# A search over score rows: three rounds of counts and one gathered tile instead of four rounds

## The chip, the cores and the metric

The kernel runs on one core of a Trainium2 chip. Its time is device time in microseconds from launch to end; several runs of the same program are given by their median. The profile is of one execution, by the hardware profiler. PE is the matrix engine (TensorE), ACT the scalar engine, DVE the vector engine, POOL the GpSimd engine, SP the engine that issues the transfers.

## The reference

The input is 8 sequences of 512 rows of 128 numbers. Two layers follow each other, each with an attention and an expert part, each behind a layer norm. The change lies in the attention of the second layer: 16 heads of width 8, where each query keeps its 51 largest scores and sets the others to zero before the softmax.

```
scores = jnp.einsum('bhqd,bhkd->bhqk', Q, K) / np.sqrt(d)
k_keep = int(s * (1.0 - SPARSITY))                 # 51 of 512
vals, idx = jax.lax.top_k(scores, k_keep)
sparse = zeros.at[rows, idx].set(vals)             # the others are 0, not -inf
attn = jax.nn.softmax(sparse, axis=-1)
out = jnp.einsum('bhqk,bhkd->bhqd', attn, V)
```

So for every one of the 8 x 16 x 512 = 65536 rows of scores the kernel must find the value of rank 51 exactly.

## The kernel before

The stage is `search_attention`. Its work comes in 32 groups (8 sequences, 4 quads of heads). A group has 16 tiles of 128 query rows by 512 keys: four heads, four blocks of queries. A row of a tile is one partition.

The threshold of a row is found by counting. A first guess comes from the spread of the row's scores (`sd`). ACT counts with a sign activation and an accumulated sum how many scores lie above the guess (L1218, into `se_junk`, the sum into `cs`); POOL turns the count into a better guess `nt` (L1074 to L1083), for eight tiles at a time. There are four rounds of 16 counts. The count of the last round (L1223) also writes the signs, `se_side`. POOL multiplies signs and scores into `se_work` (L1056), so that DVE's eight largest of a row (`se_ext`, L1267) are those just below the threshold; with the count they give the value of rank 51, if the count was no more than 3.6 away from 47.5. Rows that miss are marked in `fail` (L1112). PE sums the marks of a group (L1158) into flags, DVE reads them (L1348) and branches: in a group without a mark the plain path runs; in one with a mark DVE takes the 51 largest of each marked tile out by hand (L1285, L1288: seven maxima and six replacements).

Five groups are under way at once. While group g has its scores computed (PE L1152, copied by DVE L1253), group g - 1 is counted, group g - 2 gets its ranks, and groups g - 3 and g - 4 are masked, exponentiated and multiplied with the values. Each engine has its own program, in which a group is 16 slots (`SLOTS`). In a slot PE does up to two score matmuls, one matmul for a mask (`se_g_p`, L1171), one pair for an exponent (`se_h_p`, L1180 and L1181), and in slots 0, 3, 8 and 12 twelve matmuls with the values (`se_u_p`, L1137 and L1140). DVE turns `se_g_p` into a mask (`se_drop`, L1323), and does maxima and copies in slots 1 to 12; its rank steps (L1368 to L1394) stand between slots 12 and 13. ACT does four counts and one exponential (L1230). `se_g_p` and `se_h_p` have one buffer each, so PE, DVE and ACT go through the slots in step.

The order on each engine is written out by hand and tied by semaphores. `wait(engine, semaphore, value)` holds the whole engine; what is queued behind the wait stands too. On POOL every dependent small instruction waits for its own predecessor (`wait_own`). SP loads queries and keys of the next group (`for_scores`), the stacks for masks and exponents, the values, and the turned statistics.

Of the kernel before, what the change touches and what calls it, by code (L numbers as in the profile page):

```python
# [830 lines left out]
ROUNDS = 4  # L831
# [8 lines left out]
def search_attention(nc, m, a):  # L840
# [13 lines left out]
    with ExitStack() as c:  # L854
# [18 lines left out]
        count = sb("count", [P, 2, TILES])  # L873
# [10 lines left out]
        ext = sb("ext", [P, 2, TILES, 1 + 8])  # L884
        top = sb("top", [P, 7, 8])
        rmax = sb("rmax", [P, 2, TILES])
        pick = sb("pick", [P, 3, TILES, 1 + 8])
        thr = sb("thr", [P, TILES])
# [19 lines left out]
         s_sel, s_sp, s_fl, s_hp, s_gp, s_exp, s_mk, s_pv, s_u, s_f, s_tok, s_pass, s_pass2, s_pass3, s_split2, s_wk) = map(sem, (  # L908
             "load", "init", "ld0", "ld1", "vld0", "vld1", "kl0", "kl1", "st0", "st1", "cu", "cf0", "cf1", "cnt", "big", "nt", "po", "cfin", "du", "df0", "df1", "flag", "fin", "top",
             "sel", "sp", "fl", "hp", "gp", "exp", "mk", "pv", "u", "f", "tok", "pass", "pass2", "pass3", "split", "wk"))  # L910
# [6 lines left out]
        LAG = 1  # L917

# [64 lines left out]
        with nc.Block() as blk:  # L983
            @blk.sync
            def _(sp):
# [18 lines left out]

                for_scores(0, 0)

                def emit(g, r, batch):
                    p = r % 2
                    if not isinstance(g, int) or g + 1 < N:
                        wait(sp, s_cu, TILES * g)  # L1010
                        sp.sem_inc(s_pass3, 1)
                        for_scores(batch(-1), (r + 1) % QUADS)
                    if finals(g):
# [9 lines left out]
                        sp.dma_start(vpq[:, p, :, :, :].rearrange("p t i c -> p (t i c)"), m.vp_store[batch(2), q]).then_inc(s_vld[p], 16)  # L1023
                        released(sp, g, "T")
# [7 lines left out]
            def _(pool):  # L1032
                pool.memset(one[:, :], 1.0).then_inc(s_init, 1)
                def emit(g, r, batch):
                    n = [0]
                    base = 39 * (g - 1) + 1
                    par = (r - 1) % 2
# [12 lines left out]
                    def under(j, back):  # L1050

                        q, k = (r - back) % 2, TILES * (g - back) + j
                        wait(pool, s_cnt, 64 * (g - back) + 48 + j + 1)
                        wait(pool, s_fin, k - 7)
                        pool.sem_inc(s_pass, 1)
                        pool.tensor_tensor(work[:, j % 8, :], side[:, j, :], score[:, q, j, :], ALU.mult).then_inc(s_wk, 1)  # L1056

                    late_tile = 8
                    for s in range(SLOTS):
                        for _ in range(FINALS[s - 1] if finals(g) and s and late_tile < TILES else 0):  # L1060
                            under(late_tile, 2)
                            late_tile += 1
                        if s in (14, 15) and counts(g):
                            for j in range(4 * (s - 14), 4 * (s - 14) + 4):
                                under(j, 1)
                        if counts(g) and s and s % 2 == 0 and s // 2 - 1 < 2 * (ROUNDS - 1):

                            block = s // 2 - 1
                            rnd, group = block // 2, block % 2
                            at = slice(8 * group, 8 * group + 8)  # L1070
                            wait(pool, s_cnt, 64 * (g - 1) + 8 * (block + 1))
                            wait(pool, s_po, base + n[0])
                            pool.sem_inc(s_pass, 1)
                            did(pool.tensor_scalar(err[:, at], cs[:, par, rnd, at], 0.5, S / 2 - AIM, ALU.mult, ALU.add))  # L1074
                            wait_own()
                            did(pool.tensor_tensor(sq[:, at], err[:, at], err[:, at], ALU.mult))
                            did(pool.tensor_tensor(move[:, at], err[:, at], sd[:, par, at], ALU.mult))
                            wait_own()
                            did(pool.tensor_scalar(far[:, at], sq[:, at], 12.96, -SLOPE * GAINS[rnd], ALU.is_gt, ALU.mult))
                            wait_own()  # L1080
                            did(pool.tensor_tensor(err[:, at], move[:, at], far[:, at], ALU.mult))
                            wait_own()
                            step = pool.tensor_tensor(nt[:, par, at], nt[:, par, at], err[:, at], ALU.add)  # L1083
                            if rnd < ROUNDS - 2:
                                did(step, s_nt)
                            else:
                                did(step)
                                wait_own()
                                did(pool.tensor_scalar(level[:, par, at], nt[:, par, at], -1.0, None, ALU.mult), s_nt)
                        if s == 14 and counts(g) and (not isinstance(g, int) or g < N):  # L1090

                            wait(pool, s_sp, g - 1)
                            wait(pool, s_nt, 7 * (g - 1) + 7)
                            pool.sem_inc(s_pass, 1)
                            did(pool.tensor_copy(sd[:, 1 - par, :], m.sd[:, batch(0), r * TILES:(r + 1) * TILES]))
                            wait_own()
                            did(pool.tensor_scalar(nt[:, 1 - par, :], sd[:, 1 - par, :], -Z0, None, ALU.mult), s_nt)
                    if counts(g):

                        wait(pool, s_cnt, 64 * g)  # L1100
                        wait(pool, s_po, base + n[0])
                        wait(pool, s_nt, 7 * (g - 1) + 7)
                        pool.sem_inc(s_pass, 1)
                        did(pool.tensor_scalar(err[:, :], cs[:, par, ROUNDS - 1, :], -0.5, S / 2 - AIM, ALU.mult, ALU.add))
                        did(pool.tensor_scalar(low[:, par, :], nt[:, par, :], 0.0, None, ALU.is_ge))
                        did(pool.tensor_scalar(count[:, par, :], cs[:, par, ROUNDS - 1, :], -0.5, S / 2 + 0.25, ALU.mult, ALU.add))
                        did(pool.tensor_scalar(ext[:, par, :, 0], nt[:, par, :], -1.0, None, ALU.mult))
                        wait_own()
                        did(pool.tensor_tensor(sq[:, :], err[:, :], err[:, :], ALU.mult))
                        did(pool.tensor_scalar(count[:, par, :], count[:, par, :], ROUNDER, -ROUNDER, ALU.add, ALU.add))  # L1110
                        wait_own()
                        did(pool.tensor_scalar(fail[:, par, :], sq[:, :], 12.96, None, ALU.is_gt), s_cfin)  # L1112
                        if g_last(g):
                            n[0] += 1
                        assert n[0] == 39, n[0]
# [8 lines left out]
            def _(pe):  # L1124
# [3 lines left out]
                def emit(g, r, batch):  # L1128
# [16 lines left out]
                    for s in range(SLOTS):  # L1145
# [28 lines left out]
                        if keys(g, back):  # L1174
# [8 lines left out]
                            if i == 2 and ch >= 1:  # L1183
                                values(ch - 1, back)
# [55 lines left out]
            def _(dve):  # L1240
# [15 lines left out]
                def middle(g, r, batch, general):  # L1256
# [56 lines left out]
                    if not general:  # L1313
                        dve.sem_inc(s_top, TOPS * TILES)
# [829 lines left out]
```

## Time and profile before

| what | value |
|---|---|
| median of 3 runs | 3801.91 us (3798.95 to 3806.21) |
| profiled execution | 3799.7 us, its span 3797.9 us |
| busy, share of the span | PE 74%, DVE 60%, ACT 64%, POOL 25% |
| mean granted TensorE clock | 0.704 |
| counts on ACT, L1218 and L1223 | 1536 and 512 instructions |

The span runs from the first instruction to the last. A share is a mean over stages with different limits, so the search stage is read by itself. In a row of the timeline stand the start, the duration, the engine, the line and operation, what is written and read, and in brackets the idle time of the engine before it and what ended it. Durations overlap the next start a little, since an engine begins an instruction before the last has drained; so costs are taken from start to start.

### The profile page before, as it was taken

What the parts mean: (1) busy time and instruction counts of PE and PEld (TensorE: products, weight loads), DVE (VectorE), ACT (ScalarE), POOL (GpSimd) and SP (SyncE); (2) the same over time, 40 slices, a digit from 0 to 9 for tenths busy, and PEclk for the clock granted to TensorE, in tenths of its full rate; (3) what the DMA queues carried; (4) which work ended last, traced back from release to release, by engine and by line L of the source; (5) the groups of instructions that cost most, each with busy time, mean ns of one, the idle gap of its engine ahead of it and who ended that gap; (6) DMA issues with size and microseconds to landing.
All of it is one profiled execution on the core that took longest, in us unless ns stands there. A gap on an engine that the chain in (4) does not pass through costs nothing. (4 is left out here: it accounts for less than half of the span.)

```text
span 3797.9 us, 65581 instructions
## 1 busy us (share of the span) xinstructions
PE 2798.2 (74%) x16047; PEld 1144.3 (30%) x16047; DVE 2269.8 (60%) x4975; ACT 2442.0 (64%) x5574; POOL 945.4 (25%) x2074
## 2 busy tenths in 40 slices
PE   6888887997724677777667777776777746888877
PEld 4665655775400111111111111111111321222234
DVE  3554553333535667767777767767775435777755
ACT  2534433332349999999989999998996232656620
POOL 0000000001015544544544544544553010000000
PEclk8888888998755555555555555555555765999998
DMA  1000000000740100100101100101100053111100
GB/s 55 2 2 2 2 2 23 1 0 5 236 124 16 31 23 24 31 24 23 31 19 28 31 20 26 31 19 28 31 12 22 2 171 91 45 47 49 42 12 22
DMA packets 132818, 133.37 MB, mean 35 GB/s; under 512 B 16872, under 2 KB 115464, under 8 KB 132432
## 3 DMA queue, kind: packets, MB, share of 16 engines
q1 hardware_dynamic: 132432, 129.49, 11.9%
q14 instruction: 299, 2.45, 0.2%
q8 instruction: 87, 1.43, 0.2%
HBM read 73.73 MB, written 54.53 MB: 34 GB/s over the span
## 5 line engine op out<-in xcount | busy, mean ns | idle before, releaser
L1218 ACT ACTIVATE se_junk<-se_score,se_nt 128x512 bf16<-128x512 f32 x1536 | 1086.9, 716 | 52.6 <-DVE se_score L1253 37.7
L1056 POOL TENSOR_TENSOR se_work<-se_side,se_score 128x512 f32<-128x512 bf16 x512 | 585.8, 1169 | 250.9 <-DVE se_ext L1267 177.1
L1253 DVE TENSOR_SCALAR_CACHE_REDUCE se_score<-se_cb 128x512 f32<-128x512 f32 x512 | 347.4, 681 | 227.4 <-PE se_cb L1152 223.7
L1323 DVE TENSOR_SCALAR se_drop<-se_g_p 128x512 bf16<-128x512 f32 x512 | 351.6, 687 | 187.6 <-PE se_g_p L1171 181.8
L1180 PE MATMUL se_h_p<-se_drop,se_neg_i 128*128 128x512 bf16 x512 | 294.2, 575 | 225.7 <-ACT se_w L1230 225.6
L1171 PE MATMUL se_g_p<-se_stack_q,se_stack_k 54*128 54x512 bf16 x512 | 294.9, 576 | 209.0 <-DVE se_drop L1323 206.2
L1267 DVE MAX8 se_ext<-se_work 128x8 f32<-128x512 f32 x512 | 350.7, 686 | 123.2 <-issue 123.2
L1230 ACT ACTIVATE se_w<-se_h_p 128x512 f32<-128x512 f32 x512 | 303.0, 592 | 161.5 <-PE se_h_p L1181 159.5
L1633 DVE TENSOR_REDUCE dn_stat<-dn_s_p 128x1 f32<-128x512 f32 x512 | 324.0, 683 | 130.7 <-PE dn_s_p L1575 127.5
L1223 ACT ACTIVATE se_side<-se_score,se_level 128x512 bf16<-128x512 f32 x512 | 363.8, 727 | 0.0
L1613 ACT ACTIVATE dn_e<-dn_h_p 128x1024 f32<-128x1024 f32 x256 | 252.2, 1023 | 145.9 <-PE dn_h_p L1566 142.1
L1152 PE MATMUL se_cb<-se_score_k,se_score_q 48*128 48x512 bf16 x512 | 273.3, 580 | 56.7 <-DMA se_score_k<-parts 32.0
L1218 ACT ACTIVATION_READ_ACCUMULATOR se_junk<-se_score,se_nt 128x1 f32 x1536 | 301.6, 196 | 0.0
L1181 PE MATMUL se_h_p<-se_stack_q,se_stack_k 54*128 54x512 bf16 x512 | 291.1, 569 | 0.0
L1575 PE MATMUL dn_s_p<-dn_stack_k,dn_stack_q 48*128 48x512 bf16 x512 | 194.3, 415 | 94.8 <-DVE dn_stat L1633 57.5
L1137 PE MATMUL se_u_p<-se_w,se_vq 128*32 128x512 f32 x1024 | 246.4, 1056 | 0.7 <-ACT se_w L1230 0.7
L1180 PEld LDWEIGHTS se_h_p<-se_drop,se_neg_i 128*128 128x128 bf16 x512 | 52.8, 103 | 523.0 <-ACT se_w L1230 394.3
L1171 PEld LDWEIGHTS se_g_p<-se_stack_q,se_stack_k 54*128 54x128 bf16 x512 | 56.2, 110 | 420.8 <-DVE se_drop L1323 308.2
L1801 POOL COPY li_hs<-h2T 128x512 f32<-128x512 f32 (+1 forms) x8 | 4.9, 622 | 637.1 <-POOLq L2053 540.6
L1895 ACT ACTIVATE ge_act<-ge_up_p 128x1024 f32<-128x1024 f32 x64 | 65.5, 1023 | 146.8 <-PE ge_up_p L1851 146.7
L1074 POOL TENSOR_SCALAR se_err<-se_cs 128x8 f32<-128x8 f32 x192 | 38.2, 199 | 478.7 <-ACT se_junk L1218 473.7
L1554 PE MATMUL dn_u_p<-dn_e,dn_vq 128*32 128x512 f32 x1024 | 144.8, 639 | 7.2 <-ACT dn_e L1613 7.1
(307 smaller groups left out, 4524.0 us busy)
## 6 DMA issues: line engine op xcount, KB each, us to landing
parts<-ps_part SPq DMA_DIRECT2D x144, 128.0 KB, 2.3
se_stack_k<-parts SPq DMA_DIRECT2D x128, 96.0 KB, 2.6
parts<-pd_part SPq DMA_DIRECT2D x96, 128.0 KB, 2.4
v_store<-ps_v SPq DMA_DIRECT2D x8, 1024.0 KB, 4.5
se_vq<-v_store SPq DMA_DIRECT2D x32, 256.0 KB, 2.7
v_store<-pd_v SPq DMA_DIRECT2D x8, 1024.0 KB, 4.8
dn_vq<-v_store SPq DMA_DIRECT2D x32, 256.0 KB, 2.6
se_score_q<-parts SPq DMA_DIRECT2D x64, 96.0 KB, 2.3
```

Source lines behind the costliest of these rows:

```text
L1056: pool.tensor_tensor(work[:, j % 8, :], side[:, j, :], score[:, q, j, :], ALU.mult).then_inc(s_wk, 1)
L1152: pe.matmul(cb[:, tile % 2, :], score_q[rows_of(i), r % 2, i // 2, t * P:(t + 1) * P], score_k[rows_of(i), r % 2, i // 2, :], start=True, ...
L1171: pe.matmul(g_p[:, :], stack_k[rows_of(i, STAT), q, SIDE_MASK, i // 2, at], stack_q[rows_of(i, STAT), q, i // 2, :], start=True, stop=True ...
L1180: pe.matmul(h_p[:, :], neg_i[:, :], drop[:, ch % 2, i, :], start=True, stop=False)
L1181: pe.matmul(h_p[:, :], stack_k[rows_of(i, STAT), q, SIDE_EXP, i // 2, at], stack_q[rows_of(i, STAT), q, i // 2, :], start=False, stop=True ...
L1218: act.activation(junk[:, n % 2, :], score[:, p, col, :], ACT.Sign, bias=nt[:, p, col:col + 1], accum_out=cs[:, p, rnd, col:col + 1]).then_ ...
L1223: act.activation(side[:, col, :], score[:, p, col, :], ACT.Sign, bias=level[:, p, col:col + 1], scale=-1.0, accum_out=cs[:, p, rnd, col:co ...
L1230: act.activation(w[:, ch % 2, i, :], h_p[:, :], ACT.Exp).then_inc(s_exp, 1)
L1253: dve.tensor_scalar(score[:, p, j, :], cb[:, j % 2, :], 1.0, LOW, ALU.mult, ALU.max, accum_out=rmax[:, p, j:j + 1]).then_inc(s_cf[j % 2], 1)
L1267: dve.max(ext[:, q, j, 1:9], work[:, j % 8, :]).then_inc(s_fin, 1)
L1323: dve.tensor_scalar(drop[:, ch % 2, i, :], g_p[:, :], 0.0, None, ALU.is_lt).then_inc(s_mk, 1)
L1633: dve.tensor_reduce(stat[:, r % 2, t, i:i + 1], s_p[:, n % 2, :], AX.X, ALU.max, negate=True).then_inc(s_max[n % 2], 1)
```

## The change

Three rounds of counts stay (`ROUNDS = 3`). Rows that still miss after the third are gathered: `choose` on POOL marks the rows that are the only one of their partition in the group (`sel`), and computes one more guess for them. PE spreads the marks over the width of the query tiles (eight matmuls with the identity in slot 10), DVE multiplies the queries with them (`q_sel`), POOL adds the parts (`join`), and PE multiplies the result with the keys (slot 12): one tile whose row in a partition is the row that missed there. DVE copies it (`score_v`), ACT counts it (slot 14, behind that slot's exponential), POOL's `close` decides which rows are solved and gives the verdict, and the tile's product and maximum follow. DVE's rank steps take a 17th column and put the solved thresholds in place. Rows that are not alone, or miss again, are still taken out by hand.

The counts of a group begin eight slots earlier, in slot 8 of the slots in which its scores are computed; ACT does three in a slot. POOL's work is written in a new order. On SP the loads of the next scores stand behind those of stacks and values and wait for the extra tile's matmul, and the first load waits for two memsets.

```
-ROUNDS = 4
+ROUNDS = 3
+COUNTS = ROUNDS * TILES
+EARLY = 8
+MASK_AT, SCORE_AT, TALLY_AT = 10, 12, 14
+PACE = COUNTS // SLOTS
...
             def _(sp):
+                sp.wait_ge(s_zero, 2)
                 for_scores(0, 0)
...
+                    if not isinstance(g, int) or g + 1 < N:
+                        wait(sp, s_cu, TILES * g)
+                        wait(sp, s_vu, g)
+                        sp.sem_inc(s_pass3, 1)
+                        for_scores(batch(-1), (r + 1) % QUADS)
...
             def _(pool):
+                    def choose():
+                        wait(pool, s_cnt, COUNTS * g)
+                        wait(pool, s_sp, g - 2)
+                        wait_own()
+                        did(pool.tensor_scalar(err[:, :], cs[:, par, ROUNDS - 1, :], -0.5, S / 2 - AIM, ALU.mult, ALU.add))
...
+                        did(pool.tensor_scalar(wide[:, :], sq[:, :], 12.96, None, ALU.is_gt))
+                        fold(wide, single)
+                        wait_own()
+                        did(pool.tensor_scalar(single[:, :], single[:, :], 1.5, None, ALU.is_lt))
+                        wait_own()
+                        did(pool.tensor_tensor(sel[:, :], wide[:, :], single[:, 0:1].to_broadcast([P, TILES]), ALU.mult))
+                        wait_own()
+                        for h in range(2):
+                            did(pool.tensor_copy(sel_b[:, :, :, h, 0:ROWS],
...
+                                                 .to_broadcast([P, 2, TB, ROWS])), s_sb)
...
+                        did(pool.tensor_tensor(picked[:, :], nt[:, par, :], sel[:, :], ALU.mult))
+                        fold(picked, nt_v)
...
+                    def join():
+                        wait(pool, s_qm, g)
+                        wait_own()
+                        did(pool.tensor_tensor(q_sel[0:HALF, :, 0:2, :], q_sel[0:HALF, :, 0:2, :], q_sel[0:HALF, :, 2:4, :], ALU.add))
+                        wait_own()
+                        did(pool.tensor_tensor(q_sel[0:HALF, :, 0, :], q_sel[0:HALF, :, 0, :], q_sel[0:HALF, :, 1, :], ALU.add), s_qf)
+                    def close():
+                        wait(pool, s_vc, g)
...
+                        did(pool.tensor_tensor(solved[:, par, :], sel[:, :], ok_v[:, 0:1].to_broadcast([P, TILES]), ALU.mult))
...
+                        did(pool.tensor_tensor(fail[:, par, :], wide[:, :], plain[:, par, :], ALU.mult), s_cfin)
+                        pool.sem_inc(s_pass, 1)
+                        pool.tensor_tensor(score_v[:, :], side_v[:, :], score_v[:, :], ALU.mult).then_inc(s_vk, 1)
...
+                    if counts(g):
+                        update(g - 1, par, 1, 0)
+                    unders((8, 9), 2)
+                    if counts(g):
+                        update(g - 1, par, 1, 1)
+                    unders(range(10, 16), 2)
+                    unders((0,), 1)
...
+                    if counts(g):
+                        choose()
+                    unders((1, 2), 1)
+                    if counts(g):
+                        join()
+                    if scores(g):
+                        update(g, new, 0, 0)
+                    unders((3, 4, 5), 1)
+                    if scores(g):
+                        update(g, new, 0, 1)
+                    unders((6, 7), 1)
+                    if counts(g):
+                        close()
...
             def _(pe):
+                        if s == MASK_AT and counts(g):
...
+                            wait(pe, s_sb, 2 * g)
...
+                        if s == SCORE_AT and counts(g):
+                            wait(pe, s_qf, g)
...
             def _(act):
+                        if s < EARLY:
+                            if counts(g):
+                                for k in range(PACE):
+                                    tally(g - 1, (r - 1) % 2, PACE * (SLOTS - EARLY + s) + k)
+                        elif scores(g):
+                            for k in range(PACE):
+                                tally(g, r % 2, PACE * (s - EARLY) + k)
...
+                        if s == TALLY_AT and counts(g):
+                            wait(act, s_vcp, g)
+                            wait(act, s_nv, g)
+                            wait(act, s_vk, g - 1)
+                            act.activation(side_v[:, :], score_v[:, :], ACT.Sign, bias=level_v[:, 0:1], scale=-1.0,
+                                           accum_out=cs_v[:, 0:1]).then_inc(s_vc, 1)
...
             def _(dve):
+                    if s == MASK_AT and counts(g):
+                        wait(dve, s_mu, g)
+                        dve.tensor_tensor(q_sel[0:HALF, :, :, :].rearrange("p a t n -> p a (t n)"), db[0:HALF, :, :],
+                                          score_q[0:HALF, (r - 1) % 2, :, :], ALU.mult).then_inc(s_qm, 1)
+                    if s == SCORE_AT and counts(g):
+                        wait(dve, s_vu, g)
+                        wait(dve, s_vk, g - 1)
+                        dve.tensor_copy(score_v[:, :], db[:, 0, :]).then_inc(s_vcp, 1)
...
+                        did(dve.tensor_tensor(thr_plain[:, :], thr[:, 0:TILES], plain[:, q, :], ALU.mult))
+                        wait_own()
+                        did(dve.scalar_tensor_tensor(thr_all[:, :], solved[:, q, :], thr[:, TILES:], thr_plain[:, :], ALU.mult, ALU.add))
```

How the order moves on PE: slots 11, 12 and the start of 13 of a group before. Line numbers in these lists are those of the program each list is of.

```order
L1152 MATMUL se_cb<-se_score_k,se_score_q 128x512
L1171 MATMUL se_g_p<-se_stack_q,se_stack_k 128x512
...
L1152 MATMUL se_cb<-se_score_k,se_score_q 128x512 x2
...
L1137 MATMUL se_u_p<-se_w,se_vq 32x512 x4
L1140 MATMUL se_u_p<-se_drop,se_vpq 32x512 x4
...
L1190 MATMUL se_db<-ident,se_u_sb 128x128 x4
```

The same place on PE in the changed program, from the end of slot 10.

```order
L1292 MATMUL se_db<-ident_b,se_sel_b 112x128 x8
L1253 MATMUL se_cb<-se_score_k,se_score_q 128x512
...
L1253 MATMUL se_cb<-se_score_k,se_score_q 128x512 x2
...
L1238 MATMUL se_u_p<-se_w,se_vq 32x512 x4
L1241 MATMUL se_u_p<-se_drop,se_vpq 32x512 x4
L1299 MATMUL se_db<-se_score_k,se_q_sel 128x512 x2
...
L1309 MATMUL se_db<-ident,se_u_sb 128x128 x8
```

Eight mask matmuls come in ahead of slot 11, and the two that compute the extra tile's scores come in behind the value matmuls of slot 12.

On POOL, the end of a group's program before, from the last product of the group in hand on.

```order
L1056 TENSOR_TENSOR se_work<-se_side,se_score 128x512
...
L1104 TENSOR_SCALAR se_err<-se_cs 128x16
L1105 TENSOR_SCALAR se_low<-se_nt 128x16
L1106 TENSOR_SCALAR se_count<-se_cs 128x16
L1107 TENSOR_SCALAR se_ext<-se_nt 128x16
...
L1109 TENSOR_TENSOR se_sq<-se_err 128x16
L1110 TENSOR_SCALAR se_count<-se_count 128x16
...
L1112 TENSOR_SCALAR se_fail<-se_sq 128x16
```

The end of a group's program on POOL now, from the last product on.

```order
L1088 TENSOR_TENSOR se_work<-se_side,se_score 128x512
L1169 TENSOR_SCALAR se_err_v<-se_cs_v 128x1
L1170 TENSOR_SCALAR se_count<-se_cs_v 128x1
...
L1172 TENSOR_TENSOR se_sq_v<-se_err_v 128x1
L1173 TENSOR_SCALAR se_count<-se_count 128x17
...
L1175 TENSOR_SCALAR se_ok_v<-se_sq_v 128x1
...
L1177 TENSOR_TENSOR se_solved<-se_sel,se_ok_v 128x16
...
L1179 TENSOR_SCALAR se_plain<-se_solved 128x16
...
L1181 TENSOR_TENSOR se_fail<-se_wide,se_plain 128x16
L1183 TENSOR_TENSOR se_score_v<-se_side_v,se_score_v 128x512
```

The verdict `se_fail` was worked out from all 16 counts of the last round; now that work stands in the middle of the program, as the choice, and what is left at the end works on the one extra tile.

## Rows read from the trace of the kernel before

**Rows 1.** The page's busy shares in 40 slices: ACT, and the granted TensorE clock.

```profile
ACT  2534433332349999999989999998996232656620
...
PEclk8888888998755555555555555555555765999998
```

**Rows 2.** Windows, first to last verdict: stretch, length, PE PEld DVE ACT POOL busy, clock, DMA.

```profile
1146.00:2904.00 1758.00, 1220.86 (x3813) 265.58 (x3812) 1229.81 (x2672) 1645.56 (x4470) 871.80 (x1951) 0.56 0.09 25
```

**Rows 3.** Lines: the verdict, L1112; durations min/median/max in ns, first and last start.

```profile
L1112 POOL TENSOR_SCALAR se_fail<-se_sq x32: 254/258/259, 1145.3 to 2903.4; 128x16 f32<-128x16 f32 x32
```

**Rows 4.** Timeline of ACT in one group: start, duration, engine, line, operation.

```profile
2262.01 0.60 ACT L1230 ACTIVATE se_w<-se_h_p 128x512 f32<-128x512 f32 x1
2262.48 0.74 ACT L1223 ACTIVATE se_side<-se_score,se_level 128x512 bf16<-128x512 f32 x1
2263.19 0.74 ACT L1223 ACTIVATE se_side<-se_score,se_level 128x512 bf16<-128x512 f32 x1
```

**Rows 5.** Timeline of DVE in the same group; in brackets its idle time before.

```profile
2223.89 0.69 DVE L1267 MAX8 se_ext<-se_work 128x8 f32<-128x512 f32 x1 [3.99 <-issue]
...
2240.44 0.69 DVE L1267 MAX8 se_ext<-se_work 128x8 f32<-128x512 f32 x1
...
2250.16 0.69 DVE L1253 TENSOR_SCALAR_CACHE_REDUCE se_score<-se_cb 128x512 f32<-128x512 f32 x1 [4.04 <-PE se_cb L1152]
...
2260.22 0.30 DVE L1368 TENSOR_TENSOR se_pick<-se_ranks,se_count 128x144 f32<-128x144 f32 x1
...
2266.30 0.69 DVE L1323 TENSOR_SCALAR se_drop<-se_g_p 128x512 bf16<-128x512 f32 x1
...
2275.51 0.69 DVE L1323 TENSOR_SCALAR se_drop<-se_g_p 128x512 bf16<-128x512 f32 x1 [3.12 <-PE se_g_p L1171]
...
2280.91 0.69 DVE L1267 MAX8 se_ext<-se_work 128x8 f32<-128x512 f32 x1 [3.98 <-issue]
```

**Rows 6.** Timeline of PE in the same group.

```profile
2246.17 0.61 PE L1180 MATMUL se_h_p<-se_drop,se_neg_i 128*128 128x512 bf16 x1 [1.73 <-ACT se_w L1230]
2247.25 1.93 PE L1137 MATMUL se_u_p<-se_w,se_vq 128*32 128x512 f32 x8
2249.54 0.67 PE L1152 MATMUL se_cb<-se_score_k,se_score_q 48*128 48x512 bf16 x2
...
2274.67 0.21 PE L1158 MATMUL se_db<-se_fail,se_one 128*1 128x16 f32 x2 [2.25 <-POOL se_fail L1112]
```

**Rows 7.** Timeline of POOL in the same group.

```profile
2259.04 0.20 POOL L1074 TENSOR_SCALAR se_err<-se_cs 128x8 f32<-128x8 f32 x1 [4.21 <-ACT se_junk L1218]
...
2261.19 0.24 POOL L1089 TENSOR_SCALAR se_level<-se_nt 128x8 f32<-128x8 f32 x1 [0.20 <-POOL se_nt L1083]
2261.47 4.54 POOL L1056 TENSOR_TENSOR se_work<-se_side,se_score 128x512 f32<-128x512 bf16 x4
...
2274.26 0.26 POOL L1112 TENSOR_SCALAR se_fail<-se_sq 128x16 f32<-128x16 f32 x1 [0.19 <-POOL se_count L1110]
```

**Rows 8.** Windows: a dense stretch of PE in this group, and the next.

```profile
2246.20:2249.50 3.30, 3.30 (x14) 0.54 (x14) 0.00 (x0) 3.30 (x10) 1.01 (x5) 0.50 0.00 0
2249.50:2253.00 3.50, 2.08 (x11) 0.59 (x7) 2.84 (x7) 3.50 (x10) 0.36 (x3) 0.97 0.00 0
```

**Rows 9.** Timeline of DVE: the cast, beside a product of POOL and without.

```profile
2262.78 1.03 DVE L1388 CAST se_stat_part<-se_stat 128x32 bf16<-128x32 f32 x1
...
2889.27 0.20 DVE L1388 CAST se_stat_part<-se_stat 128x32 bf16<-128x32 f32 x1
```

**Rows 10.** Hand search of a missed tile on DVE: timeline, then the maximum's line.

```profile
1954.33 0.69 DVE L1285 MAX8 se_top<-se_score 128x8 f32<-128x512 f32 x1 [0.18 <-DVE se_ext L1267]
...
1966.27 0.69 DVE L1253 TENSOR_SCALAR_CACHE_REDUCE se_score<-se_cb 128x512 f32<-128x512 f32 x1 [0.49 <-DVE se_count L1292]
...
L1285 DVE MAX8 se_top<-se_score x14: 694/695/696, 1954.3 to 2637.2; 128x8 f32<-128x512 f32 x14
```

**Rows 11.** The page's DMA issues: the queries of scores; last, us from issue to landing.

```profile
se_score_q<-parts SPq DMA_DIRECT2D x64, 96.0 KB, 2.3
```

More of the change, by code:

```diff
@@ L1050, in under @@
                     def under(j, back):
-                        q, k = (r - back) % 2, TILES * (g - back) + j
-                        wait(pool, s_cnt, 64 * (g - back) + 48 + j + 1)
-                        wait(pool, s_fin, k - 7)
+                        group = g - back
+                        wait(pool, s_cnt, COUNTS * group + COUNTS - TILES + j + 1)
+                        wait(pool, s_fin, (TILES + 1) * group + j - 6 if j >= 8 else (TILES + 1) * (group - 1) + 8 + j + 2)
                         pool.sem_inc(s_pass, 1)
-                        pool.tensor_tensor(work[:, j % 8, :], side[:, j, :], score[:, q, j, :], ALU.mult).then_inc(s_wk, 1)
@@ L1058, in emit @@
[L1058 to L1074, printed above, removed]
+                        pool.tensor_tensor(work[:, j % 8, :], side[:, j, :], score[:, (r - back) % 2, j, :], ALU.mult).then_inc(s_wk, 1)
@@ L1080, in emit @@
[L1080 to L1103, printed above, removed]
+                            did(pool.tensor_tensor(several[:, 16 - 2 * w_:16 - w_], x[:, 0:w_], x[:, w_:2 * w_], ALU.add))
+                            x = several[:, 16 - 2 * w_:16 - w_]
+                        wait_own()
+                        did(pool.tensor_tensor(last[:, 0:1], x[:, 0:1], x[:, 1:2], ALU.add))
@@ new lines, in close, with unders @@
+                        pool.tensor_tensor(score_v[:, :], side_v[:, :], score_v[:, :], ALU.mult).then_inc(s_vk, 1)
+                    def unders(js, back):
+                        if finals(g) if back == 2 else counts(g):
+                            for j in js:
+                                under(j, back)
+                    if counts(g):
[3 more added lines that the diff above has]
+                        update(g - 1, par, 1, 1)
@@ new lines, in emit @@
+                    unders((1, 2), 1)
[9 more added lines that the diff above has]
+                        close()
+                    have = (OLD if counts(g) else 0) + (NEW if scores(g) else 0) - (isinstance(g, int) and g == 0)
```

182 lines of the change are left out of this document (131 added, 51 removed).

## The prediction

> **What bounds the kernel now.** I read the page by slices first, then the busy time of the search stage as one window, then one group of that stage engine by engine. In the slices of the stage ACT stands at 8 or 9 tenths and the TensorE clock at its lower level [rows 1]. Between the first and the last verdict of a group ACT is busy 94% of the time, DVE and PE 70%, POOL 50% [rows 2]. The 32 verdicts (`se_fail`) stand (2903.4 − 1145.3) / 31 = 56.7 us apart [rows 3]; this period is what the change can alter, 31 times.
>
> ACT's own work in a period is 64 counts and 16 exponentials. One count follows the other after 0.70 us, an exponential takes 0.47 [rows 4]: 64 × 0.70 + 16 × 0.47 = 52.3 us. The other 4.4 us it waits, and the group shows where. Let 0 be DVE's first maximum (2223.89). The ninth starts at 16.5, a copy of scores waits 4.04 us for PE and starts at 26.3, the rank steps start at 36.3, the mask after them at 42.4, the mask of the next slot 0 at 51.6 after 3.12 us of waiting, the next group's first maximum at 57.0 [rows 5]. The 4.04 us come from ACT: PE's `se_h_p` waits 1.73 us for an exponential, then does 2.29 us of value matmuls, then the score matmuls [rows 6]. The 3.12 us are the boundary: POOL gives its verdict at 50.4 [rows 7], PE's flag matmul follows 0.4 later [rows 6], and DVE reads the flags and branches, 6.2 us from flag to first maximum. So the period is ACT's in the middle and a round trip ACT, POOL, PE, DVE at the end.
>
> **What the change removes.** Of 64 counts 48 stay, and one for the extra tile: 15 × 0.70 = 10.5 us of ACT per period, 326 us over 31 periods if ACT alone mattered. It does not: with ACT at 49 × 0.70 + 16 × 0.47 = 41.8 us, the period is set by what else must happen in turn, and I walk that chain through one group, with the same zero.
>
> **POOL's part of the chain.** The ninth maximum frees the buffer for product 0 of the new group, and on POOL this product now stands ahead of the choice of rows. The maximum ends at 17.1 today; I take 16.8, since one PE wait for ACT before it goes. Product 1.13 (a quarter of 4.54 [rows 7]), reset of threshold two small steps, 0.8: the choice starts at 18.9. ACT's last count, behind its exponential of slot 6, is an estimate of 17.6 (slot 0's ends 4 us before the first maximum; 7 slots of 3 × 0.70 + 0.47 are 18.0, and PE's `se_h_p` holds it up by some 3.5): done before that. A dependent step of small POOL instructions is 0.40: six steps take 2.39 from `se_err` to the end of `se_level` [rows 7]. Up to the mask that is 10 steps, 4.0, and two broadcast copies of 128x384. The trace has no such copy. Bounds: a small step, 0.25, and a product, 1.13; I take 0.5, nearer the small end, since a copy reads one operand and 384 elements instead of 512. Mask ready at 23.9. The rest of the choice is ten steps, 4.1; two products 2.3; the join of the masked queries, again not in the trace, between 0.7 and 2.3 by the same two rows, taken as 1.9: at 32.2 the gathered queries are ready. The eight mask matmuls and DVE's masking lie beside this (they start after 24 and end before 30), so they cost the chain nothing; they cost PE 1.0 and DVE 1.2.
>
> **PE's part.** On PE the score matmuls of the extra tile stand behind the slot's value matmuls. With PE no longer held by ACT, the values of slot 8 end at about 22.0 (25.65 today). From there to the extra scores PE has six score matmuls (0.43 each), four `se_g_p` (0.54) and four pairs `se_h_p` (1.08), the mask 1.0, values 2.3 and 1.1 of waiting for DVE, less 0.5 of overlap: 13.0, so 35.0; scores 1.1, DVE's copy 0.7: DVE starts its rank steps at 36.8 if the clock stays at the lower level. If the matmuls run at the upper level, PE waits for the join instead: 32.2 + 1.1 + 0.7 = 34.0. In the trace the clock rises right after such a dense stretch: 0.50 while PE is busy 3.30 of 3.30 us, then 0.97 over the next 3.5 us, in which PE is busy 2.08 [rows 8]. PE will be dense from 18 to 36, and will idle again once it is fast, so I take the middle, 35.4. The Trainium skill (TensorE: Matmul & The Clock Gate, "Part 1: The HAM clock gate") says that the default state is throttled and activity releases the throttle; the rows agree, and by the rule alone, with the clock up throughout, the sum would be that of the first rival.
>
> **From the rank steps to the next group.** These took 6.1 [rows 5]. Two steps are new and the tensors are 17 wide instead of 16: + 0.8. Four of them wait for POOL's products today: the cast took 1.03 beside a product and 0.20 without one [rows 9]. After the change five products (tiles 3 to 7) fall in this stretch, but between them stand two threshold updates of 2.4, so fewer steps are hit: bounds 4.0 and 7.0, taken 6.2. The Trainium skill (SBUF — State Buffer, "SBUF: two separate sides") says that a DVE operation with two SBUF inputs and a GpSimd operation exclude each other for the whole instruction. That would hit the two new steps and the three rank products as well, which no row of this group shows beside a product, and put the stretch at its upper bound. Then: mask 0.6; `se_g_p` and `se_h_p` 1.7; exponential 0.5; count of the extra tile 0.9, which stands behind that exponential on ACT; the closing verdict, six steps and latency, 2.8; flag to first maximum 6.2 plus up to 0.6 for the maximum of the extra tile, taken 6.5. With 0.3 of hand-overs: 19.5 (17.3 to 20.3). Period: 35.4 + 19.5 = 54.9, which is 1.8 less than now; 31 × 1.8 = 56 us.
>
> **What comes back.** The rank search by hand for a missed tile takes 1966.27 − 1954.33 = 11.9 us of DVE, and 14 of its maxima are two tiles [rows 10]. I repeated the counting rule on the reference's inputs, as numbers alone: four rounds leave two tiles, as in the trace; after three rounds 81 of 65536 rows miss, 79 of them alone in their partition of a group, and after the extra tile four tiles in three groups are left. Two more: 24 us, and about 4 because the two old ones find less slack: + 28. The first group has nothing to hide its chain behind: about 27 us from the last count to the verdict (13.3 to the join as above, 10.5 of updates and products, 2.7 for the verdict) instead of the 2 us of eight small steps today, against 16 counts less (11) and a start 5 us earlier (seven copies of 0.69 that its first count no longer waits for), and the memsets that now precede the first load, which no row shows (0 to 4.5, four products; taken 2): + 11; the last group, without new scores to copy, gives back about 6. Together + 5 (−10 to + 15). SP's loads of the next scores now wait for the extra scores, near 34; their first reader is PE's next slot 0 near 46, and such a load lands in 2.3 us [rows 11]: nothing. The per-tile waits of ACT and its earlier start on a group cost nothing, since ACT has 13 us to spare.
>
> Sum: − 56 + 28 + 5 = − 23 us on the profiled execution of 3799.7 us (span 3797.9), so 3777; that execution is 2.2 under the median of 3801.9, so the median should be 3779.
>
> **Rivals.** *First, the clock rises and POOL's loop is the bound.* After the join at 32.2 POOL has two updates and five products, 10.5, and the verdict, 2.7: 45.4, and 0.2 + 6.5 to the next first maximum, 52.1. No faster PE helps below that. About 52.5: 31 × − 4.2 + 33 = − 97, 3705. For it: rows 8; against: the mean clock of the stage, 0.56 [rows 2]. *Second, slower: the extra scores queue behind the value matmuls on PE.* At the lower clock DVE gets them at 36.8, later than its rank steps start today (36.3), and with all the rank steps beside products (7.0) the period is 36.8 + 20.3 = 57.1: 31 × 0.4 + 33 = + 45, 3847. It decides from 36.1 on, where the period saved (1.1) no longer pays for the 33 us. For it: the lower clock almost everywhere [rows 1]; against: PE's density. *Third, the extra tile does not rescue the rows* (several misses in a partition, or a row missed again): every further tile is 11.9 us; ten of them on the forecast make 3898. Against: the count on the inputs, which gave the old trace's two tiles exactly.
>
> **How the numbers follow.** Forecast 46%, with its own range 3745 to 3815; first rival 24%; second 23%; third 7%. What the runs can tell from no change is 0.2%, 7.6 us. Faster by more: 32 of the forecast's 46 and the first rival's 24, 56%. Within: 8 of the forecast, 3 of the second, 1 of the third, 12%. Slower: 6, 20 and 6, 32%. The range of 8 in 10 reaches from the first rival to the second: 3700 to 3847.
>
> **What would show it.** Right: verdicts near 55 us apart; ACT idle by 10 us or more per group, waiting for `se_h_p`; the choice starting 17 to 20 us after the first maximum; the extra scores on PE directly behind value matmuls; 28 maxima in the hand search. Wrong: a gathered tile ready much later than 32 us (POOL's copies or join dearer than a product); rank steps starting before 34; a granted clock above 0.75 in the stage; verdicts closer than 52.

## The result, and the profile after

The changed kernel takes 3820.98 us (median of 20 runs, 3800.48 to 3842.92), the one before 3798.97 us (20 runs, 3789.56 to 3810.29): 1.0055 of the time before, interval 1.0038 to 1.0072. It is 21 us slower; 23 us faster was forecast. The profiled execution after took 3819.3 us, its span is 3817.1 us, 19.2 more than before.

Busy shares in 40 slices, as in [rows 1], then three windows as in [rows 2]: the time from first to last verdict, 18.2 us of one group, its choice to its extra scores, and 18 us at the same place in the next group.

```profile
ACT  2434333333357776777778777777773233656620
...
PEclk8878888998755555555655555555555756979998
...
1148.60:2906.60 1758.00, 1253.17 (x4047) 288.86 (x4117) 1289.32 (x2869) 1313.89 (x3488) 1074.33 (x2467) 0.57 0.09 25
2198.70:2216.90 18.20, 16.17 (x54) 3.53 (x54) 12.25 (x27) 16.15 (x44) 13.44 (x38) 0.50 0.00 1
2254.50:2272.50 18.00, 14.89 (x54) 3.58 (x55) 12.72 (x27) 16.54 (x45) 13.17 (x40) 0.59 0.00 1
```

ACT fell from 1645.6 to 1313.9 us in a stretch of the same length, POOL rose from 871.8 to 1074.3. The clock of the stage did not move (0.56, now 0.57). The last two rows are the ones to look at. PE is busy 16.17 of 18.20 us at a granted clock of 0.50, its lower level, and in the next group 14.89 of 18.00 at a mean of 0.59. Of 24 groups without a hand search 17 are like the first row (0.50 or 0.51) and seven like the second. Over these 24, from 18 to 36 us after the first maximum, PE is busy 15.6 of 18 us at a mean clock of 0.53; in the kernel before it was 12.6 at 0.55. So PE became denser there and got no more clock.

The verdict's line, as in [rows 3], and the maxima of the hand search, as in [rows 10].

```profile
L1181 POOL TENSOR_TENSOR se_fail<-se_wide,se_plain x32: 218/218/220, 1148.1 to 2906.3; 128x16 f32<-128x16 f32 x32
...
L1415 DVE MAX8 se_top<-se_score x28: 694/695/697, 1420.7 to 2643.7; 128x8 f32<-128x512 f32 x28
```

The verdicts are (2906.3 − 1148.1) / 31 = 56.7 us apart, to a tenth what they were [rows 3]. That mean hides two things. The intervals between groups without a hand search went from 56.76 to 56.07 us (means of 26 and of 25); the three intervals with a hand search now exceed that by 38.0 us together, two before by 15.1. From the first score matmul to the last maximum of a group the stage took 1842.2 us before and 1849.4 after: 7.5 more up to the first verdict, 31 × 0.69 = 21.3 less, 22.9 more of hand search, 1.9 less at the ends. The other 12 us of the two spans stand outside the stage (4.7 less ahead of it, 16.7 more behind it).

One group of the changed kernel, engine by engine, as in [rows 5 to 7]. DVE:

```profile
2180.77 0.70 DVE L1397 MAX8 se_ext<-se_work 128x8 f32<-128x512 f32 x1 [2.98 <-issue]
...
2209.03 1.22 DVE L1451 TENSOR_TENSOR se_q_sel<-se_db,se_score_q 112x1024 bf16<-112x1024 f32 x1 [1.01 <-PE se_db L1292]
...
2217.09 0.69 DVE L1456 COPY se_score_v<-se_db 128x512 f32<-128x512 f32 x1 [2.03 <-PE se_db L1299]
2217.69 0.76 DVE L1514 TENSOR_TENSOR se_pick<-se_ranks,se_count 128x153 f32<-128x153 f32 x1
...
2220.52 1.19 DVE L1538 CAST se_stat_part<-se_stat 128x32 bf16<-128x32 f32 x1
2221.75 1.08 DVE L1540 TENSOR_TENSOR se_stat_rest<-se_stat,se_stat_part 128x32 f32<-128x32 f32 x1
...
2223.31 0.69 DVE L1465 TENSOR_SCALAR se_drop<-se_g_p 128x512 bf16<-128x512 f32 x1
...
2236.51 0.70 DVE L1397 MAX8 se_ext<-se_work 128x8 f32<-128x512 f32 x1 [3.02 <-issue]
```

PE:

```profile
2207.89 1.10 PE L1292 MATMUL se_db<-ident_b,se_sel_b 128*112 128x128 bf16 x8
...
2213.72 1.93 PE L1238 MATMUL se_u_p<-se_w,se_vq 128*32 128x512 f32 x8
...
2216.01 1.03 PE L1299 MATMUL se_db<-se_score_k,se_q_sel 112*128 112x512 bf16 x2
...
2230.26 0.21 PE L1259 MATMUL se_db<-se_fail,se_one 128*1 128x16 f32 x2 [1.31 <-POOL se_fail L1181]
```

POOL and ACT:

```profile
2199.25 0.21 POOL L1126 TENSOR_SCALAR se_err<-se_cs 128x16 f32<-128x16 f32 x1 [0.31 <-ACT se_side L1337]
...
2203.29 0.96 POOL L1140 CAST se_sel_b<-se_sel 128x384 bf16<-128x384 f32 x2 [0.17 <-POOL se_sel L1137]
...
2210.72 1.16 POOL L1161 TENSOR_TENSOR se_q_sel<-se_q_sel 112x512 bf16<-112x512 bf16 x1
2212.06 0.67 POOL L1163 TENSOR_TENSOR se_q_sel<-se_q_sel 112x256 bf16<-112x256 bf16 x1 [0.18 <-POOL se_q_sel L1161]
...
2220.50 2.28 POOL L1088 TENSOR_TENSOR se_work<-se_side,se_score 128x512 f32<-128x512 bf16 x2
...
2227.38 0.19 POOL L1169 TENSOR_SCALAR se_err_v<-se_cs_v 128x1 f32<-128x1 f32 x1 [4.60 <-ACT se_side_v L1358]
...
2229.89 0.22 POOL L1181 TENSOR_TENSOR se_fail<-se_wide,se_plain 128x16 f32<-128x16 f32 x1 [0.18 <-POOL se_plain L1179]
```

```profile
2225.86 0.60 ACT L1353 ACTIVATE se_w<-se_h_p 128x512 f32<-128x512 f32 x1 [4.62 <-PE se_h_p L1282]
2226.35 0.71 ACT L1358 ACTIVATE se_side_v<-se_score_v,se_level_v 128x512 bf16<-128x512 f32 x1
```

With the first maximum as 0, the choice starts at 18.5, the masks are ready at 23.5 but PE takes them in slot 10, at 27.1; the join ends at 32.0; the extra scores start at 35.2, directly behind 2.3 us of value matmuls that began when the join was already done. DVE waits 2.03 us for them and starts its rank steps at 36.9. Then ACT waits 4.62 us, counts the extra tile at 45.6, POOL gives its verdict at 49.1.

### The profile page after: what moved, and what is told of

It reads as the page before. It is cut to its first block and busy times, and to the rows that moved or that the text cites. A ratio compares the mean times of both kernels' runs of the same rounds, so it can differ in the third digit from the quotient of the medians.

```text
span 3817.1 us, 66863 instructions
## 1 busy us (share of the span) xinstructions
PE 2846.4 (75%) x16288; PEld 1172.6 (31%) x16367; DVE 2335.1 (61%) x5178; ACT 2119.1 (56%) x4614; POOL 1159.9 (30%) x2620
## 5 line engine op out<-in xcount | busy, mean ns | idle before, releaser
L1333 ACT ACTIVATE se_junk<-se_score,se_nt 128x512 bf16<-128x512 f32 x1024 | 725.5, 713 | 75.7 <-DVE se_score L1383 52.8
L1253 PE MATMUL se_cb<-se_score_k,se_score_q 48*128 48x512 bf16 x512 | 284.7, 591 | 85.4 <-DVE se_score L1383 52.7
L1281 PE MATMUL se_h_p<-se_drop,se_neg_i 128*128 128x512 bf16 x433 | 249.3, 576 | 46.7 <-ACT se_w L1353 46.3
L1333 ACT ACTIVATION_READ_ACCUMULATOR se_junk<-se_score,se_nt 128x1 f32 x1024 | 196.9, 192 | 0.0
L2143 DVE SCALAR_TENSOR_TENSOR ge_acc<-ge_out_p,ge_share,ge_acc 128x128 f32<-128x128 f32 x224 | 64.7, 344 | 117.0 <-PE ge_out_p L2014 117.0
```

What stands on the lines that cost most here:

```text
L1253: pe.matmul(cb[:, tile % 2, :], score_q[rows_of(i), r % 2, i // 2, t * P:(t + 1) * P], score_k[rows_of(i), r % 2, i // 2, :], start=True, ...
L1281: pe.matmul(h_p[:, :], neg_i[:, :], drop[:, ch % 2, i, :], start=True, stop=False)
L1333: act.activation(junk[:, n % 2, :], score[:, p, col, :], ACT.Sign, bias=nt[:, p, col:col + 1], accum_out=cs[:, p, rnd, col:col + 1]).then_ ...
```

## The experiments

All were timed beside the kernel before on the same chip; a ratio is to that. A period is the mean of the intervals between verdicts without a hand search (the first two and the last left out); marks inside a group count from its first maximum and are medians over the groups without a hand search (24 to 27 of them).

**Three rounds and nothing else.** The kernel before with 48 counts, three in a slot, POOL's four updates moved along with them (slots 3, 6, 8 and 11). No row is marked, so there is no hand search:

```
-ROUNDS = 4
+ROUNDS = 3
...
-                            for n in range(4 * s, 4 * s + 4):
+                            for n in range(3 * s, 3 * s + 3):
...
-                        did(pool.tensor_scalar(fail[:, par, :], sq[:, :], 12.96, None, ALU.is_gt), s_cfin)
+                        did(pool.tensor_scalar(fail[:, par, :], sq[:, :], 1.0e9, None, ALU.is_gt), s_cfin)
```

> The kernel before with three rounds of counts, three in a slot, and nothing else of the change; it leaves out the marking of rows that miss (no row is marked, none is taken out by hand), so 81 rows keep a threshold that is not exact. It shows what the 16 counts are worth alone. Theory: ACT was the bound only in slots 6 to 9 (3.5 us); without it the rank steps start near 34.3 instead of 36.3, the round trip after them stays 20.7: period 55.0, 31 x 1.8 = 56 us, and 15 us of hand search less: 3799 - 71 = 3728 (3700 to 3750). Rival, ACT's time is the period: 10.5 us less in each group, 46.3, and 3799 - 326 - 15 = 3458.

Measured 3603.21 us, ratio 0.9462 (0.9443 to 0.9481); period 51.00. POOL's last products of a group, and its rank steps on DVE:

```profile
2070.77 4.59 POOL L1056 TENSOR_TENSOR se_work<-se_side,se_score 128x512 f32<-128x512 bf16 x4
...
2073.53 0.82 DVE L1368 TENSOR_TENSOR se_pick<-se_ranks,se_count 128x144 f32<-128x144 f32 x1
2074.38 1.16 DVE L1371 SCALAR_TENSOR_TENSOR se_pick<-se_pick,se_ext 128x144 f32<-128x144 f32 x1
...
2076.97 0.20 DVE L1388 CAST se_stat_part<-se_stat 128x32 bf16<-128x32 f32 x1 [0.38 <-DVE se_stat L1381]
...
2077.88 0.69 DVE L1323 TENSOR_SCALAR se_drop<-se_g_p 128x512 bf16<-128x512 f32 x1
```

Both expectations fell. 16 counts less are worth 5.76 us of period, between the 1.8 and the 10.5 that were expected. The rank steps start at 32.7 (before 36.1; first maximum of this group at 2040.75), and up to the mask they take 3.9 us (4.35 in this group) instead of 6.1, because POOL's products end before the casts (here at 2075.36): a cast takes 0.20 against 1.03 in [rows 9]. So the counts saved were worth 31 × 5.76 = 179 us, not the 56 that the walk allowed them.

**The extra scores ahead of the values.** The changed kernel, PE's slot 12:

```
+                            if s == SCORE_AT and counts(g):
+                                extra_scores()
                             if i == 2 and ch >= 1:
                                 values(ch - 1, back)
```

> The changed kernel with one edit: on PE the two matmuls of the extra tile's scores stand ahead of slot 12's value matmuls, not behind them. Chain theory: in a group (first maximum = 0) the gathered queries are ready at 32.5, the extra scores now start at 35.9 because 2.3 us of value matmuls stand before them, and all that follows (rank steps at 37.1, verdict at 49.3, next first maximum at 56.1) hangs on them. Moved ahead they start near 33.0, the rank steps near 34.7: 2.3 us less per group, verdicts 53.8 us apart (53.3 to 54.6, since the rank steps may meet other products of POOL), the whole 31 x 2.3 = 71 us under the changed kernel's 3821: 3750 (3735 to 3770). Rival, POOL's or ACT's own work is the bound of the loop: no change, verdicts 56 apart, 3815 to 3825. Rival, the loss lies outside the stage (the clock in later stages): verdicts as in the chain theory, but the whole stays above 3780.

Measured 3763.75 us, ratio 0.9896 (0.9878 to 0.9913); period 53.59, that is 2.48 less. One group's PE and DVE:

```profile
2189.71 1.04 PE L1248 MATMUL se_db<-se_score_k,se_q_sel 112*128 112x512 bf16 x2
2190.68 1.94 PE L1238 MATMUL se_u_p<-se_w,se_vq 128*32 128x512 f32 x8
...
2190.96 0.68 DVE L1461 COPY se_score_v<-se_db 128x512 f32<-128x512 f32 x1
2191.56 0.59 DVE L1519 TENSOR_TENSOR se_pick<-se_ranks,se_count 128x153 f32<-128x153 f32 x1
```

The rank steps start at 35.0 instead of 37.1 (here 35.4, from a first maximum at 2156.11), and the period follows. The chain theory holds in place and size: the queue on PE set the loop of the changed kernel.

**The extra count one slot earlier.** `TALLY_AT = 13` instead of 14, nothing else.

> The changed kernel with one edit: ACT counts the extra tile in slot 13 instead of slot 14 (so before the exponential that waits for the rank steps). Chain theory: the count moves from 45.7 to 38.3 after the first maximum, the verdict is then POOL's (last product ends 42.0, closing 2.7: 44.7 instead of 49.3), and PE, which today waits 1.3 us for the verdict in slot 0, finds it ready: 1.3 us less per group, verdicts some 54.8 us apart, 3821 - 40 = 3781 (3765 to 3795). Rival, the closing verdict is not on the loop (PE and DVE slots set it): no change, 3815 to 3825.

Measured 3803.36 us, ratio 1.0007 (0.9989 to 1.0025); period 55.31, 0.76 less where 1.3 was expected. The verdict did come early, but PE was not there to read it:

```profile
2220.21 0.22 POOL L1181 TENSOR_TENSOR se_fail<-se_wide,se_plain 128x16 f32<-128x16 f32 x1 [0.18 <-POOL se_plain L1179]
...
2224.25 0.21 PE L1259 MATMUL se_db<-se_fail,se_one 128*1 128x16 f32 x2
```

Four microseconds lie between them. So the closing verdict, behind the extra count, cost the loop under 1 us; PE's and DVE's slots 13 to 15 bring it to the same place.

**Both edits together.**

> Both edits together: extra scores ahead of the value matmuls, extra count in slot 13. Chain theory: 2.3 + 1.3 = 3.6 us less per group, period 52.5, whole 3821 - 112 = 3709 (3695 to 3735); POOL's own chain (last product near 42, closing 2.7, then 7 to the next first maximum) would stop it near 52. Rival, POOL bound already: at most 1.5 us per group, above 3770.

Measured 3762.4 us, ratio 0.9895 (0.9879 to 0.9911); period 53.39. The second edit adds 0.2 us to the first, not 1.3: neither theory's number, since behind the extra scores the slots bind, not POOL (its verdict is ready at 45.2, PE reads it at 46.4).

**A shorter chain.** Both edits, and:

```
-MASK_AT, SCORE_AT, TALLY_AT = 10, 12, 13
+MASK_AT, SCORE_AT, TALLY_AT = 9, 11, 13
...
+                    if counts(g):
+                        join()
                     unders((1, 2), 1)
-                    if counts(g):
-                        join()
...
+                    if counts(g):
+                        close()
                     unders((6, 7), 1)
-                    if counts(g):
-                        close()
```

> The version with both edits of before (extra scores ahead of the values, extra count in slot 13), and three more: the masks of the queries in slot 9 (not 10) and the extra scores in slot 11 (not 12) on PE and DVE; on POOL the join stands ahead of products 1 and 2, and the closing verdict ahead of products 6 and 7. In the run with both edits the masks are ready at 24.2 after the first maximum but wait for slot 10 (27.5), the join waits for two products (till 30.0) and ends at 32.4, the rank steps start at 35.2, the verdict comes at 45.2, PE reads it at 46.4; period 53.0. Chain theory: scores at 31.5, rank steps at 33.5 (DVE's own slots, 32.7 without an extra tile, and 0.7 of copy), verdict 43, PE at the flags 44.6: period 51.3 (50.8 to 52.3), 31 x 1.7 = 53 us under 3762: 3710 (3690 to 3735). Rival, POOL's total work or the slot dance of PE, DVE and ACT is the bound: period 53, 3755 to 3770.

Measured 3732.85 us, ratio 0.9825 (0.9798 to 0.9852); period 53.34. One group's DVE, POOL and PE (first maximum at 2131.92):

```profile
2163.98 0.69 DVE L1461 COPY se_score_v<-se_db 128x512 f32<-128x512 f32 x1 [0.94 <-PE se_db L1248]
...
2167.59 0.45 DVE L1519 TENSOR_TENSOR se_pick<-se_ranks,se_count 128x153 f32<-128x153 f32 x1
...
2174.89 0.22 POOL L1181 TENSOR_TENSOR se_fail<-se_wide,se_plain 128x16 f32<-128x16 f32 x1 [0.18 <-POOL se_plain L1179]
...
2178.93 0.21 PE L1266 MATMUL se_db<-se_fail,se_one 128*1 128x16 f32 x2
```

The extra scores are copied at 31.9 and the verdict stands at 43.1, yet the rank steps start at 35.5: DVE gets to them no earlier, and PE reads the verdict some 4 us after it is ready. The rival has it, in its second form: not POOL but the slots of PE and DVE bind, at 53.3 us. With 16 counts less and no extra tile they ran at 51.0; the 2.3 us between are put down to the 1.2 us of masking, 0.7 of copy and PE's ten matmuls that stand in those slots, which no run separates. The stage is 10.5 us shorter than with both edits (1762.5 against 1773.0), most of it before the third verdict; by the two ratios the whole is some 27 us shorter, and where the rest of these stands is not shown. This is the fastest kernel here that leaves no row inexact.

**Without the later stages.** Both kernels, each without what follows the second layer's attention:

```
-                phase(layer_norm, 1, 1, "ln3_")
-                phase(project, a, False)
-                phase(dense_attention, a)
-                phase(experts, a, False)
```

> The kernel before, without what stands behind the attention of the second layer (its third norm, projection, dense attention and second expert part are left out; the result so far is stored). It gives the time up to the end of the search stage and its output product without the later stages, whose clock differs from run to run: in six profiles of kernels with equal later stages these took 859 to 882 us. Expected some 3000 us, runs within 10 us of each other.

> The changed kernel, cut in the same way. Theory A (the search stage itself costs what the two profiles show from first score to last maximum, 1849.4 against 1842.2, and the rest of the 21 us is the clock of later stages): 7 us more than the kernel before cut likewise (2 to 12). Rival B (the search stage itself is 21 us slower in most runs, and the profiled one was a good one): 16 to 26 us more.

Measured 3037.89 us (3025.39 to 3041.87) and 3035.76 us (3025.28 to 3040.28): 2 us less, with five runs each uncertain by 9. That excludes rival B's 16 to 26; it cannot tell theory A's 7 from nothing. By the profiles the stage costs some 4 us more: it took 1842.2 to 1844.7 us in three executions of the search before, 1845.1 to 1849.4 in six of the changed one. The runs differ by more than the 10 us expected.

**A pause behind the search.** Dependent copies on DVE between the search and its output product: 15 in the kernel before and in the changed one (7.8 us from the start of their memset), in the changed one also 145 (67.8 us) and 40 (19.4 us):

```
             phase(search_attention, a)
+            phase(pause, a)
```

> The kernel before with a pause of some 11 to 14 us (15 dependent copies of 128x512 on DVE, nothing on PE) between the search and its output product. Up to there the changed kernel is as fast as the one before, and its extra time stands in later stages whose code is the same, where the granted clock shows more low stretches. Theory, moment: the time of day at which the later stages start decides how many low stretches they get, and the kernel before happens to hit a good one: the pause costs its length and 10 to 20 us more (3823 to 3835). Theory, code or history of the search: the pause costs its length alone: 3799 + 12 = 3811 (3806 to 3817).

> The changed kernel with the same pause. Moment: anything from 3810 to 3840, no more than chance that it is 3821 + 12. Code or history: 3833 (3826 to 3840).

> The changed kernel with a pause of some 105 to 125 us (145 dependent copies). If the denser use of PE in the changed search (0.71 of the time against 0.69) is what lowers the clock later, a rest gives it back: its length on top of 3805 rather than of 3821. If not: 3821 and its length.

Over the kernel before in the same session these were 1.0025 (1.0007 to 1.0042), 1.0022 (1.0005 to 1.0040) and 1.0210 (1.0188 to 1.0231), in us 9.5, 8.4 and 80. Less the pause: 1.7 for the kernel before, 0.6 and 12 for the changed one, which had 21 without a pause. The moment theory (the time at which the later stages start decides how much of the low clock they get) asked 10 to 20 of the kernel before, and that is not seen; the missing 20 us of the changed kernel speak for it. The long rest decides nothing: 12, uncertain by 8, lies between the 6 and the 22 of its two cases. So the changed kernel was run again, beside a third pause on the same chip.

> The changed kernel as it is, beside the kernel before on this chip. If the 21 us belong to the kernel, they come again (14 to 27 us over the kernel before). If they were one chip's or one session's, 0 to 12.

> The changed kernel with a pause of some 20 us (40 copies of 0.43 and what lies around them) behind the search. With a pause of some 9 us it was 6.6 us over the kernel before, where 21 + 9 was to be expected if the later stages always paid the same. Moment theory: the later stages depend on when they start, so time less pause is again not the changed kernel's own, but differs from it by 8 us or more. Code or history of the search: the changed kernel's own time on this chip plus 20 (within 8).

Measured 1.0038 (1.0017 to 1.0060), 14 us, and 1.0089 (1.0058 to 1.0121), 34 us, of which 19.4 are the pause: 14 are left. Here the later stages cost the same with and without the pause. The moment theory is not borne out; five measurements of the changed kernel's excess give 21, 0.6, 12, 14 and 14 us, each uncertain by 6 to 12. Their mean is 12, but 21 and 0.6 lie further apart than that uncertainty allows, and these runs do not separate pause, chip and session. The question stays open.

Where such microseconds stand is seen in the dense attention, whose code is equal. Three windows of the changed kernel, then one of the kernel before:

```profile
3324.60:3344.60 20.00, 16.70 (x102) 4.24 (x99) 16.29 (x35) 13.14 (x15) 0.00 (x0) 1.00 0.23 66
3345.00:3398.00 53.00, 53.00 (x190) 11.13 (x188) 27.48 (x53) 22.91 (x25) 0.00 (x0) 0.50 0.08 25
3400.00:3420.00 20.00, 17.06 (x102) 4.29 (x101) 15.81 (x36) 12.25 (x15) 0.00 (x0) 1.00 0.20 64
```

```profile
3396.00:3410.00 14.00, 14.00 (x54) 3.20 (x55) 6.43 (x12) 5.13 (x7) 0.00 (x0) 0.52 0.01 2
```

The clock fell to its lower level for 53 us in one and for 14 in the other. From execution to execution, of whatever kernel, this stage took 471 us (mean clock 0.95) to 506 us (0.85). By the times the changed kernel loses some 8 us more outside its search stage than the one before (the mean of 12, less the 4 of the stage). The profiles do not show it: from the last maximum to the end, less the pause, two executions of the kernel before took 866 and 893 us, five of the changed one 868 to 891. Whether the changed kernel really gets more of the low clock, and why, is open.

## Why the prediction was wrong

**What bounds the kernel** was read half right. ACT's rate did matter more than "ACT in the middle" allowed. The forecast had no number for three rounds without the extra tile; the same walk, made for that run, gave a period of 55.0, and 51.0 was measured. What it left out is in [rows 9]: with 16 counts less and no extra tile, POOL's products are over before DVE's casts.

**POOL's part of the chain** came as forecast: choice at 19.1 (18.9; the terms given for it add up to 18.7), masks at 24.1 (23.9), join ended at 32.5 (32.2), the two copies 0.96 (1.0), the join 2.0 (1.9).

**PE's part** holds the step that failed: "so I take the middle, 35.4". It put half of what a higher clock would give into the sum. The rank steps start at 37.1. The walk at the lower clock, 36.8, was the right one: over 24 groups PE was busy 15.6 of these 18 us, and the clock had a mean of 0.53. In the seven groups with 0.59 the rank steps start 0.2 us earlier (37.0 against 37.2), where "the middle" took 1.4 off. [rows 8] was a single rise, and no row showed that density brings the clock up in this stage. The rule of the Trainium skill weighed there (TensorE: Matmul & The Clock Gate, "Part 1: The HAM clock gate"), that activity releases the throttle, is not what these windows show. That the queue on PE sets the rank steps is shown by moving the two matmuls (35.0); what the upper level throughout would give, no run shows.

The prediction had named the place where it turns: from 36.1 on, the period saved no longer pays for what comes back. Most of its signs of being right came all the same (the choice at 19.1, the extra scores directly behind value matmuls, 28 maxima), because they are signs of the second rival too.

**From the rank steps to the next group**, 19.5 forecast, 18.9 measured: up to the mask the rank steps took 5.6 (6.2 forecast, 6.1 before), and the two new ones 0.2 each. In the group shown two steps were hit in full, the cast (1.19) and the subtraction (1.08), which lay beside a product, and the first (0.76) in part. That lies between the bounds of 4.0 and 7.0, and below the value taken.

So the period is 56.07 against a forecast of 54.9: 0.69 saved, not 1.8; 21 us instead of 56. That is the mechanism of the second rival (the scores queue on PE at the lower clock), without its full price, 57.1, because the rank steps cost less than its 7.0. Of the 5.76 us that fewer counts give, 5.07 are gone again in the changed kernel: rank steps 4.4 later, 1.7 longer, the rest of the loop 1.1 shorter. Moving the scores gave back 2.5 of these. The changed kernel also begins its counts earlier and has POOL's work in a new order; no run has these without the extra tile, so the tile's own share is not shown.

**What comes back** was nearly right: two more tiles, 22.9 us (28); first group and ends + 5.6 (5). With the measured period the forecast's own sum would have been − 21 + 28 + 5 = + 12; the profiled stage is 7 longer.

**What no term held** is the time outside the stage: the sum put it at nothing without a reason. In the profiled executions it was 5 less ahead of the stage and 17 more behind it; by the times it is some 8 on average, and its cause stays open. The first rival (clock up, 3705) and the third (the extra tile fails) are excluded by the 0.57 of the stage and the 28 maxima.

## What to carry to other kernels

Work taken off the busiest engine is paid out only as far as the loop's other engines can follow: run the removal alone first (here 179 us), so that the cost of what replaces it is seen by itself. When the sum takes the middle between two walks, ask which of its signs would tell them apart. A new round trip costs what it queues behind at each stop; the two matmuls that came 2.3 us too late decided between slower and 1% faster. A forecast that needs a higher TensorE clock needs a row in which that stage gets it.

## What was not expected of the hardware

PE was busy 53.00 of 53.00 us in the dense attention at a granted clock of 0.50. In the 20 us before, at 1.00, it was busy 16.70, and in 20 us after it, at 1.00 again, 17.06. A PE without a gap did not bring the clock up there for 53 us, and the rows do not show why it fell. A DVE copy of 128x512 f32 within SBUF took 0.43 us in the pauses, against 0.69 from PSUM to SBUF. Two GpSimd copies of 128x384 with a broadcast source took 0.96 us, a sum of two 112x512 bf16 tiles 1.16.
